# A scale of x per batch, context maxima spread over the steps, and two convolutions in attention's drain

## The chip, the cores and the metric

The kernel runs on one core of one Trainium2 chip. The metric is the device time of one execution in microseconds (us); three executions of the kernel before were timed, and one more was profiled. The engines are TensorE (PE; its weight loads are PEld), VectorE (DVE), ScalarE (ACT), GpSimd (POOL) and SyncE (SP), whose queue issues the DMAs of this kernel in program order.

## The reference

One decoder layer on x of 8 x 256 x 512 (batch, position, channel), with a layer norm after each of three parts:

```python
x = _layernorm(x + _L0_attn_ref(x, q1_w, k1_w, q2_w, k2_w, v_w, o_w, lambda_param))
x = _layernorm(x + _L0_xattn_ref(x, k, fside, ctx, ctx, 8))
x = _layernorm(x + _L0_ffn_ref(x, w1, w3, w2))

# _L0_attn_ref: 16 heads of 32
attn1 = softmax(q1 @ k1.T / sqrt(32)); attn2 = softmax(q2 @ k2.T / sqrt(32))
out = (attn1 - lam * attn2) @ v;  return merge_heads(out) @ o_w.T
# _L0_xattn_ref: kv[i, j] = v[i] * x2[j] inside groups of 8 channels
y = causal_conv(kv, k) + kv * skip;  out[j] = sum_i y[i, j] * x1[i]
# _L0_ffn_ref: the weights rounded to -s, 0, s with s = mean(abs(w))
g = silu(x @ w1q.T) * (x @ w3q.T);  return g @ w2q.T
```

## The kernel before, in words

Exact products of fp32 are made from two f16 halves, hi and lo: three matmuls (hi hi, hi lo, lo hi) each. A value is first multiplied by a power of two taken from the maximum of its tensor, so that its halves fit; the inverse is folded into a later factor. So before anything is split, its tensor's maximum must be known in all partitions.

The function `attention` has one block per engine. Each engine's program is written out by hand, and semaphores join them: an engine goes through its instructions in the order in which they stand.

- *Start.* SP (L369 to L389) loads the filter and lambda rows, the whole of x (four pieces of 1 MB, L372), the weights of q1, k1, q2, k2 and v (1 MB each, L374), and later the output weight, context chunks and, in four rounds, the copies of batch 0's q and k into `stack` (L387), which doubles as the stage of x. VectorE takes the maxima (L1024 to L1031 and `weight_max`, L979), makes the scales in phases (`scale_of`), and writes lo halves; ScalarE writes hi halves. TensorE then projects batch 0.
- *Steps.* `steps` runs step(0, FIRST), six of step(b, FULL) and step(7, LAST), one for each batch, each of 16 slots, one slot per head. In a slot TensorE makes a head's scores (`ps_s`, two buffers), VectorE the row maxima (L844), the reciprocal of the head before and `neg_bias` (L851), ScalarE four exponentials with their sums (L626; the scale is a register loaded once from `score_scale`), POOL the share and ratio of the two softmaxes (L744, L747), VectorE `mixed` (L865). Four slots later TensorE transposes `mixed`, and ScalarE copies it to `mixedT` at the head of a slot (L621). At slots 3, 7, 11 and 15 TensorE multiplies with v (the PV product, L499), waiting for `mixedT`. Between, the steps project the next batch, split the x of the batch after it (`split_x`, L605 and L831, with one scale for all batches), and carry the output projection, residual and layer norm of the batch before.
- *Other work put in slots.* Step 0 holds the output weight's hi half on ScalarE and its lo half on POOL (L775, L777), and the maxima of most of the eight context chunks on VectorE (`CTX_MAX_AT`); step 1 the last two and the context's scale. From there ScalarE multiplies y1's transposes by that scale as it copies them (L607). Each FULL step also loads the next x into `xT`, its load being queued on SP where the step's loads stand (L338).
- *Drain.* The last two heads, the last output projections, the residual and the layer norm of batch 7, and the transposes of y1 on TensorE (L575).

`convolution_feed_forward` then runs 128 units, filter h = unit // 4 of 32: VectorE makes the products of y1 and the context columns (`product`, L1453, two halves of 1024 columns per filter), ScalarE their hi half, POOL their lo half, TensorE the convolution as a Toeplitz matmul (`conv`, L1249), VectorE gates it with rows of the context (`gate`, L1463). The rows of the filter after next are loaded by SP (`load_gate_rows`, L1191) into the two buffers that start out in `x_halves` and `xT`. In the same slots ScalarE rounds the ternary weights (L1339, L1345) and TensorE runs the feed forward of finished rows. SP's loads stand in the order of the units, so one that waits for a ternary weight (`load_pieces`, L1200) holds those behind it.

## Time and profile before

| | |
|---|---|
| three executions | 1066.47 to 1067.44 us, median 1067.1 |
| the profiled execution | 1067.26 us, its span 1065.5 us |
| busy TensorE, VectorE, ScalarE, POOL | 939.9 (88%), 770.8 (72%), 620.2 (58%), 460.6 us (43%) |
| start, to the first matmul | 30.7 us |
| step 0; step 1; a full step; step 7 | 68.1; 57.4; 55.7; 51.9 us |
| drain | 512.5 to 532.3 us |
| convolution and feed forward | 532.3 to 1065.5 us |
| granted TensorE clock, mean | 0.97 |

The windows view gives, for one stretch of the span, its length, each engine's busy time with its number of instructions, the mean granted clock of TensorE, and the DMA engines' share. A timeline row gives start and duration, engine, line, operation, out<-in with shapes, and in brackets how long the engine stood idle before it and what it was released by. A waits row gives who waited for whom: total, number of waits, longest. Times are us unless marked ns, and L numbers are lines of the kernel before.

### The profile page before, as it was taken

To read this page: it belongs to the slowest core of one execution; us is meant where nothing else is said; L and a number is where in the kernel's file an instruction comes from. 1 tells how busy PE (TensorE), PEld (TensorE's weight loads), DVE (VectorE), ACT (ScalarE), POOL (GpSimd) and SP (SyncE) were. 2 spreads that over 40 slices of the span, in tenths; PEclk is the share of its full clock that TensorE was granted. 3 is DMA by queue.
4 is the path that set the end of the run, shared out by engine and by line. 5 is a ranking of instruction groups with operands and counts; after the bars stand their busy time and mean duration, and the time that the engine had idled before them with its cause. 6 is when DMAs were issued, how large, how long until landed. Compare 5 with 4: busy or idle time off the path is not lost. (4 is left out here: it accounts for less than half of the span.)

```text
span 1065.5 us, 20427 instructions
## 1 busy us (share of the span) xinstructions
PE 939.9 (88%) x7237; PEld 655.8 (62%) x7237; DVE 770.8 (72%) x1443; ACT 620.2 (58%) x1739; POOL 460.6 (43%) x806
## 2 busy tenths in 40 slices
PE   0876899999999999986577999999999999999995
PEld 0754667767677777754344566666666666666663
DVE  7986888898989797988555657657575765657554
ACT  0767789999989989987467763323332232332131
POOL 0014323232323232333167645857567575756420
PEclk9998899999999999998788999999999999999998
DMA  9697646665686668672068755534544453454000
GB/s 364 184 176 163 110 66 134 116 134 115 129 161 130 130 119 179 122 170 68 21 184 246 227 133 120 140 92 112 138 129 109 115 143 92 112 135 115 20 12 29
DMA packets 67095, 138.35 MB, mean 130 GB/s; under 512 B 4817, under 2 KB 37649, under 8 KB 61617
## 3 DMA queue, kind: packets, MB, share of 16 engines
q1 hardware_dynamic: 66992, 137.04, 55.1%
q8 instruction: 58, 0.95, 0.4%
q14 instruction: 45, 0.36, 0.1%
HBM read 103.38 MB, written 16.86 MB: 113 GB/s over the span
## 5 line engine op out<-in xcount | busy, mean ns | idle before, releaser
L626 ACT ACTIVATE probs<-ps_s,neg_bias 128x256 f32<-128x256 f32 x512 | 237.2, 482 | 42.2 <-DVE neg_bias L851 41.2
L1249 PE MATMUL ps_c<-w_qkv,prod_hi 128*128 128x512 f16 (+3 forms) x1024 | 218.9, 305 | 14.5 <-DVE gated L1463 7.7
L1398 POOL TENSOR_TENSOR prod_lo<-prod,prod_hi 128x1024 f16<-128x1024 f32 x64 | 140.2, 2195 | 146.2 <-ACT prod_hi L1332 120.8
L844 DVE TENSOR_REDUCE row_max<-ps_s 128x4 f32<-128x1024 f32 x128 | 156.4, 1222 | 60.6 <-PE ps_s L420 59.5
L1292 PE MATMUL ps_h<-y_hi,w_qkv 128*128 128x256 f16 x704 | 158.4, 273 | 0.0
L1292 PE MATMUL ps_h<-y_lo,w_qkv 128*128 128x256 f16 x704 | 158.4, 273 | 0.0
L443 PE MATMUL ps_p<-x_halves,w_qkv 128*128 128x256 f16 x1344 | 156.2, 273 | 1.3 <-DVE qk L857 1.3
L1249 PE MATMUL ps_c<-w_qkv,prod_lo 128*128 128x512 f16 (+3 forms) x512 | 149.5, 305 | 0.0
L1249 PEld LDWEIGHTS ps_c<-w_qkv,prod_hi 128*128 128x128 f16 x1024 | 100.4, 99 | 78.6 <-issue 22.3
L443 PEld LDWEIGHTS ps_p<-x_halves,w_qkv 128*128 128x128 f16 x1344 | 131.6, 98 | 16.5 <-DVE qk L857 1.8
L1500 DVE SCALAR_TENSOR_TENSOR g<-h,ffn_scal,ps_h 128x256 f32<-128x256 f32 x88 | 41.9, 477 | 129.7 <-ACT h L1363 129.7
L1363 ACT ACTIVATE h<-ps_h 128x256 f32<-128x256 f32 x88 | 33.8, 384 | 146.2 <-PE ps_h L1292 146.2
L865 DVE SCALAR_TENSOR_TENSOR mixed<-probs,ratio 128x256 f32<-128x256 f32 x252 | 115.4, 499 | 1.3 <-POOL ratio L747 1.3
L626 ACT ACTIVATION_READ_ACCUMULATOR probs<-ps_s,neg_bias 128x1 f32 x512 | 108.7, 212 | 0.0
L744 POOL TENSOR_SCALAR share<-sums,neg_lam 128x2 f32<-128x2 f32 x128 | 41.4, 323 | 142.3 <-ACT probs L626 141.6
L1332 ACT CAST prod_hi<-prod 128x1024 f16<-128x1024 f32 x64 | 66.8, 1044 | 44.6 <-DVE prod L1453 44.5
L1453 DVE TENSOR_TENSOR prod<-y1T,qk 128x1024 f32<-128x1024 f32 x64 | 85.2, 1333 | 5.8 <-PEq L191 3.6
L420 PE MATMUL ps_s<-stack 96*128 96x256 f16 x512 | 79.9, 279 | 8.7 <-ACT probs L626 6.1
L429 PE MATMUL ps_t<-ident,mixed 128*128 128x128 f32 x496 | 77.9, 281 | 7.6 <-ACT mixedT L621 7.0
L747 POOL TENSOR_TENSOR ratio<-share,inv 128x2 f32<-128x2 f32 x128 | 38.3, 299 | 97.6 <-DVE inv L849 92.6
L621 ACT COPY mixedT<-ps_t 128x512 f32<-128x512 f32 x124 | 74.9, 604 | 8.8 <-PE ps_t L429 7.7
L1292 PEld LDWEIGHTS ps_h<-y_hi,w_qkv 128*128 128x128 f16 x704 | 68.9, 98 | 15.5 <-issue 0.8
(212 smaller groups left out, 1704.5 us busy)
## 6 DMA issues: line engine op xcount, KB each, us to landing
stack<-qk SPq DMA_DIRECT2D x90, 256.0 KB, 6.2
x_halves<-in_ctx_gate SPq DMA_DIRECT2D x16, 1024.0 KB, 9.8
xT<-in_ctx_gate SPq DMA_DIRECT2D x16, 1024.0 KB, 7.1
w_chunk<-in_wffn SPq DMA_DIRECT2D x8, 1056.0 KB, 12.4
toeplitz<-filt_halves_dram SPq DMA_DIRECT2D x8, 1024.0 KB
w_qkv<-toeplitz SPq DMA_DIRECT2D x32, 256.0 KB, 4.5
late_pieces<-in_wpieces SPq DMA_DIRECT2D x7, 768.0 KB, 6.5
y1T<-in_wproj SPq DMA_DIRECT2D x5, 1024.0 KB, 15.4
```

The lines of the kernel that those rows point to most:

```text
L420: ins = pe.matmul(ps_s[:, 2 * (slot % 2) + w, s, :], stack[:, blk, j, 0, w, s * P:s * P + P], stack[:, blk, j, 1, w, :], start=True, stop= ...
L429: ins = pe.matmul(ps_t[:, kb, s * P:s * P + P], mixed[:, h % 2, s, kb * P:kb * P + P], ident[:], start=True, stop=True, is_transpose=True, ...
L443: ins = pe.matmul(ps_p[:, i, :], w4(w, w_at + i)[:, c, blk * P:blk * P + P], x[:, 1 - par, c * S:c * S + S], start=(c == 0 and k == 0), st ...
L621: act.copy(mixedT[:, h % PER_BLK, :, :], ps_t[:]).then_inc(mixedT_ready, 1)
L626: ins = act.activation(probs[:, slot % 4, w, s, :], ps_s[:, 2 * (slot % 2) + w, s, :], ACT.Exp, bias=neg_bias[:, slot % 2, w, s:s + 1], sc ...
L844: dve.tensor_reduce(row_max[:, hp], ps_s[:, 2 * hp:2 * hp + 2], AX, ALU.max).then_inc(max_done, 1)
L865: ins = dve.scalar_tensor_tensor(out=mixed[:, h % 2, s, :], in0=probs[:, h % 4, 1, s, :], scalar=ratio[:, h % 4, s:s + 1], in1=probs[:, h ...
L1249: ins = pe.matmul(ps_c[:, n % 2, mb * P:D], x[:, h % 2, cols].rearrange("p g i j -> p (g i j)"), toep[:, h % TOEP_SLOTS, half, 0:D - mb * ...
L1292: ins = pe.matmul(ps_h[:, n % 2, i, :], ternary[:, c, i, kc * P:kc * P + P], x[:, k % 2, kc, :], start=(kc == 0 and half == 0), stop=(kc = ...
L1332: act.copy(prod_hi[:, h % 2, at], prod[:, h % 2, at]).then_inc(hi_ready, 1)
L1398: pool.tensor_tensor(prod_lo[:, h % 2, at], prod[:, h % 2, at], prod_hi[:, h % 2, at], ALU.subtract).then_inc(lo_ready, 1)
L1453: dve.tensor_tensor(prod[:, h % 2, at], y1T[:, at, h * CH:(h + 1) * CH].unsqueeze(3).broadcast_to([P, half_groups, CH, CH]), cols.unsqueez ...
```

## The change

Four things are moved or added.

1. *x scaled per batch.* Only x(0) is loaded before the weights, 0.5 MB; x(1) comes behind the fourth weight, x(2) and x(3) behind the output weight, x(4) to x(7) between the second and third round of stack copies. x(0) and x(1) live in `xT`, the others in `y1T`. x(0) and x(1) have scales of their own from the start (columns CX, CX1); the maxima of x(2) to x(7) are taken by VectorE in slots 3 to 7 of step 0, turned and spread over the partitions by TensorE (slots 8, 9), and made into scales in slot 10 (`x_scales`). The first splits by them are at slots 11 to 15 of step 0. So `score_scale`, `neg_score_scale` and `attn_unscale` have columns for each batch, the filter and lambda maxima move to the second phase of scales, and the exponentials take their scale from a column of `score_scale` (an operand per partition) instead of a register. The ninth, empty batch of x is gone.
2. *Context maxima spread.* One chunk's maximum in each of steps 1 to 6 (slot 2), two in step 7 (slots 1 and 3), the context's scale in step 7 (slots 4 to 7). The transposes of y1 are copied without a scale; the context columns of each filter are scaled instead, by ScalarE (slot 10 of step 7, then in the convolution's units).
3. *Output weight's lo half* from POOL (two operations a half) to VectorE (one), at slot 14 of step 0 and slot 2 of step 1.
4. *Convolutions 0 and 1 in the drain.* VectorE makes 512 + 512 columns of filter 0's product before mix(14) and 512 of filter 0 with 1024 of filter 1 behind output(2); ScalarE and POOL split them; TensorE runs units 0 and 1 between the last output projection and the transposes of y1. The tiles for it lie in the room of `stack`, the results in the banks of `ps_s`. The convolution's own block starts with the last 512 columns of filter 0, gates 0 and 1, and unit 2.

```diff
-CTX_MAX_AT = ((0, 4), (0, 6), (0, 8), (0, 10), (0, 13), (0, 14), (1, 0), (1, 1))
+FIRST_X_HI_SLOTS, FIRST_X_LO_SLOTS = (11, 12), (13, 15)
+X_MAX_SLOTS, X_ROW_SLOT, X_PUT_SLOT, X_TAKE_SLOT, X_SCALE_SLOT = (3, 4, 5, 6, 7, 7), 8, 9, 9, 10
+CTX_MAX_AT = ((1, 2), (2, 2), (3, 2), (4, 2), (5, 2), (6, 2), (7, 1), (7, 3))
+COLS_SLOT = 10
-OUT_HI_SLOTS, OUT_LO_SLOTS = (6, 10), (7, 11)
+OUT_HI_SLOTS, OUT_LO_AT = (6, 8), ((0, 14), (1, 2))
-PHASES = (slice(CK, CK1 + 1), slice(CQ2, CK2 + 1), slice(CV, CO + 1))
+PHASES = (slice(CX, CK1 + 1), slice(CK, CK2 + 1), slice(CV, CO + 1))
...
+LAST_PAIR = slice(24, 32)
+EARLY = ((0, slice(0, 8)), (0, slice(8, 16)), (0, slice(16, 24)), (1, slice(0, 16)))
...
-            for k in range(X_PIECES):
-                sp.dma_start(x_stage[:, x_piece(k)], d["xT"][:, x_piece(k)]).then_inc(x_loaded[k], 16)
+            load_x(0)
+            load_weight(0)
...
+            stack_copies(1)
+            for n in range(4, B):
+                load_x(n)
+            stack_copies(2)
...
-                                                 bias=neg_bias[:, slot % 2, w, s:s + 1], scale=score_scale[w],
+                                                 bias=neg_bias[:, slot % 2, w, s:s + 1], scale=t["score_scale"][:, 2 * b + w:2 * b + w + 1],
...
-                act.activation(pair[:, 2 * k:2 * k + 2, second, :], ps_g[:].rearrange("p (c s) -> p c s", c=2),
-                               ACT.Copy, scale=t["ctx_scal"][:, 0:1]).then_inc(yT_ready, 1)
+                act.copy(pair[:, 2 * k:2 * k + 2, second, :], ps_g[:].rearrange("p (c s) -> p c s", c=2)).then_inc(yT_ready, 1)
...
+                pe.wait_ge(t["toep_loaded"][0], 16)
+                pe.wait_ge(mixedT_ready, last + 15)
+                pe.wait_ge(t["early_lo"], 1)
+                conv_unit(pe, t, 0).then_inc(t["conv_done"], 1)
+                pe.wait_ge(resid_done, m * SB + 1)
+                pe.wait_ge(t["early_lo"], 2)
+                conv_unit(pe, t, 1).then_inc(t["conv_done"], 1)
...
+                for k in range(4):
+                    pool.wait_ge(t["early_hi"], k + 1)
+                    product_lo(pool, t, *EARLY[k]).then_inc(t["early_lo"], 1)
...
+            def scale_cols(h):
+                act.wait_ge(cols_loaded[h % 2], 16 * (h // 2 + 1))
+                act.activation(ctx_cols[h % 2], ctx_cols[h % 2], ACT.Copy, scale=t["ctx_scal"][:, 0:1]).then_inc(cols_scaled, 1)
...
-                if n < UNITS:
+                if 2 <= n < UNITS:
                     conv(n)
```

VectorE at the start, before (`x_max` are the four pieces of x, `y1T` holds the staged weights, L134 is the first lo half of a weight, for which the first matmul waits):

```order
L1024 TENSOR_REDUCE part_max<-x_rows 32x1
L1026 TENSOR_REDUCE part_max<-lam 128x1
L1027 TENSOR_SCALAR part_max<-part_max 128x1
L1030 TENSOR_REDUCE x_max<-stack 128x1 x4
L1031 TENSOR_REDUCE part_max<-x_max 128x1
L979 TENSOR_REDUCE part_max<-y1T 128x1 x3
L985 TENSOR_SCALAR maxima<-maxima 128x5
...
L979 TENSOR_REDUCE part_max<-y1T 128x1
L1041 SCALAR_TENSOR_TENSOR x_halves<-stack,scale,x_halves 128x512 x2
L134 SCALAR_TENSOR_TENSOR w_qkv<-y1T,scale,w_qkv 128x4x128 x8
```

The same stretch of VectorE in the change:

```order
L1143 TENSOR_REDUCE part_max<-xT 128x1
L1096 TENSOR_REDUCE part_max<-y1T 128x1 x3
L1102 TENSOR_SCALAR maxima<-maxima 128x3
...
L1153 TENSOR_REDUCE part_max<-x_rows 32x1
L1155 TENSOR_REDUCE part_max<-lam 128x1
L1156 TENSOR_SCALAR part_max<-part_max 128x1
L931 SCALAR_TENSOR_TENSOR x_halves<-xT,scale,x_halves 128x512 x2
L1096 TENSOR_REDUCE part_max<-y1T 128x1
L1143 TENSOR_REDUCE part_max<-xT 128x1
L134 SCALAR_TENSOR_TENSOR w_qkv<-y1T,scale,w_qkv 128x4x128 x8
```

Four maxima of x became one of half a piece ahead of the weights; the filter's and lambda's moved behind the first scales, and x(1)'s maximum stands before the first lo half.

VectorE in the drain, before (from mix(14) to the residual):

```order
L934 SCALAR_TENSOR_TENSOR mixed<-probs,ratio 128x256 x2
L950 RECIPROCAL inv<-sums 128x4
L934 SCALAR_TENSOR_TENSOR mixed<-probs,ratio 128x256 x2
L942 SCALAR_TENSOR_TENSOR o_whole<-ps_o,scale,inv_rows 128x256
L945 TENSOR_TENSOR o_lo<-o_whole,o_hi 128x256
L942 SCALAR_TENSOR_TENSOR o_whole<-ps_o,scale,inv_rows 128x256
```

And in the change (`stack_room<-y1T,qk` is a piece of the product, `qk` holding the context columns):

```order
L212 TENSOR_TENSOR stack_room<-y1T,qk 128x512 x2
L1043 SCALAR_TENSOR_TENSOR mixed<-probs,ratio 128x256 x2
L1065 RECIPROCAL inv<-sums 128x4
L1043 SCALAR_TENSOR_TENSOR mixed<-probs,ratio 128x256 x2
L1051 SCALAR_TENSOR_TENSOR o_whole<-ps_o,scale,inv_rows 128x256
L1054 TENSOR_TENSOR o_lo<-o_whole,o_hi 128x256
L212 TENSOR_TENSOR stack_room<-y1T,qk 128x512
L212 TENSOR_TENSOR stack_room<-y1T,qk 128x1024
L1051 SCALAR_TENSOR_TENSOR o_whole<-ps_o,scale,inv_rows 128x256
```

Two products moved ahead of mix(14) and two between the outputs of the last two head groups; the residual and layer norm follow as before.

ScalarE at the head of the convolution's block, before (`w_qkv` takes the ternary weights, `prod_hi` is a product's hi half):

```order
L1332 CAST prod_hi<-prod 128x1024 x2
L1389 TENSOR_LOAD ffn_scal
L1339 ACTIVATE rounded<-w_chunk,round_at,inv_mean 128x512
L1332 CAST prod_hi<-prod 128x1024
L1339 ACTIVATE rounded<-w_chunk,round_at,inv_mean 128x512
L1345 ACTIVATE w_qkv<-rounded,round_at 128x512
L1332 CAST prod_hi<-prod 128x1024
L1339 ACTIVATE rounded<-w_chunk,round_at,inv_mean 128x512
L1345 ACTIVATE w_qkv<-rounded,round_at 128x512
L1339 ACTIVATE rounded<-late_pieces,round_at,inv_mean 128x512
L1345 ACTIVATE w_qkv<-rounded,round_at 128x512
```

And in the change (L217 is the hi half):

```order
L217 CAST stack_room<-stack_room 128x512
L1505 TENSOR_LOAD ffn_scal
L1453 ACTIVATE rounded<-w_chunk,round_at,inv_mean 128x512 x2
L1459 ACTIVATE w_qkv<-rounded,round_at 128x512
L217 CAST stack_room<-stack_room 128x1024
L1453 ACTIVATE rounded<-w_chunk,round_at,inv_mean 128x512
L1459 ACTIVATE w_qkv<-rounded,round_at 128x512
L1453 ACTIVATE rounded<-late_pieces,round_at,inv_mean 128x512
L1459 ACTIVATE w_qkv<-rounded,round_at 128x512
```

A hi half of 512 columns and one of 1024 stand before the third ternary weight, where there were four of 1024; the rest now lies in the drain.

## Rows read from the trace of the kernel before

**Rows 1.** Windows, by stage: length; busy PE, PEld, DVE, ACT, POOL; clock, DMA, GB/s.

```profile
56.50:124.60 68.10, 50.59 (x396) 37.49 (x394) 50.97 (x101) 49.73 (x167) 22.08 (x40) 0.91 0.78 140
...
182.00:237.70 55.70, 51.99 (x450) 40.41 (x449) 48.20 (x102) 50.48 (x174) 17.22 (x55) 1.00 0.65 125
...
460.60:512.50 51.90, 37.84 (x248) 23.38 (x247) 42.44 (x102) 43.00 (x156) 19.21 (x55) 0.84 0.47 109
...
600.00:1065.50 465.50, 450.55 (x3322) 297.00 (x3319) 287.94 (x477) 152.43 (x279) 264.63 (x337) 0.99 0.42 107
```

**Rows 2.** Timeline of VectorE and TensorE, 0 to 31 us: start, duration, instruction.

```profile
2.73 0.81 DVE L1024 TENSOR_REDUCE part_max<-x_rows 32x1 f32<-32x640 f32 x1 [1.87 <-DMA x_rows<-in_filt]
...
7.45 2.29 DVE L1030 TENSOR_REDUCE x_max<-stack 128x1 f32<-128x2048 f32 x1 [2.92 <-DMA stack<-in_xT]
...
15.03 2.29 DVE L1030 TENSOR_REDUCE x_max<-stack 128x1 f32<-128x2048 f32 x1 [0.21 <-DMA stack<-in_xT]
...
24.95 0.17 DVE L986 TENSOR_SCALAR pow<-maxima 128x5 int32<-128x5 int32 x1
...
30.72 22.56 PE L587 MATMUL ps_s<-x_halves,w_qkv 128*128 128x256 f16 x192 [30.72 <-DVE w_qkv L134]
```

**Rows 3.** TensorE's waits in step 0 (72-90, 90-107, 107-124.6): total, times, longest.

```profile
PE ps_t L429 <- ACT mixedT L621: 4.4, 1, 4.4
PE ps_o L499 <- ACT mixedT L621: 3.2, 1, 3.2
...
PE ps_o L499 <- ACT mixedT L621: 2.9, 1, 2.9
...
PE ps_o L499 <- ACT mixedT L621: 3.6, 1, 3.6
```

**Rows 4.** ScalarE's waits in the whole of step 0.

```profile
ACT probs L626 <- DVE neg_bias L851: 8.8, 11, 1.7
ACT x_halves L605 <- DMA xT<-in_xT: 5.7, 1, 5.7
```

**Rows 5.** The tile rounded: ACTIVATE with one and with two pointer operands, ns min/median/max.

```profile
L1345 ACT ACTIVATE w_qkv<-rounded,round_at x33: 707/709/719, 539.6 to 644.5; 128x512 f16<-128x512 f32 x33
...
L1339 ACT ACTIVATE rounded<-late_pieces,round_at,inv_mean x21: 805/814/821, 545.6 to 640.2; 128x512 f32<-128x512 f32 x21
```

**Rows 6.** ScalarE's waits in step 3, four heads from 237.6 and from 264.9.

```profile
ACT probs L626 <- DVE neg_bias L851: 1.5, 4, 0.4
...
ACT probs L626 <- DVE neg_bias L851: 0.3, 1, 0.3
```

**Rows 7.** ScalarE's waits in step 7.

```profile
ACT probs L626 <- DVE neg_bias L851: 4.4, 11, 0.8
```

**Rows 8.** Timeline of the drain, VectorE and TensorE.

```profile
512.99 0.88 DVE L934 SCALAR_TENSOR_TENSOR mixed<-probs,ratio 128x256 f32<-128x256 f32 x2 [2.06 <-PE ps_t L529]
...
528.26 2.00 PE L575 MATMUL ps_s<-ident,y 128*128 128x128 f32 x8 [5.73 <-DVE y L972]
```

**Rows 9.** Chain of waits at the convolution's start: start, us, what.

```profile
532.31 1.24 DVE prod L1453
...
534.69 2.14 POOL prod_lo L1398
...
536.97 3.37 PE ps_c L1249 x12
...
541.05 2.01 DVE prod L1453
...
546.38 0.62 ACT w_qkv L1345
...
549.79 13.94 DMA x_halves<-in_ctx_gate
```

**Rows 10.** Timeline of SP's queue at the convolution's start.

```profile
534.01 0.93 SPq L1202 DMA_DIRECT2D late_pieces<-in_wpieces  x2
```

**Rows 11.** The page's DMA issues: KB each, median us to landing.

```profile
late_pieces<-in_wpieces SPq DMA_DIRECT2D x7, 768.0 KB, 6.5
```

More of the change, by code:

```diff
@@ L45 @@
 ROUND_AT = 1.5 * 2.0 ** 23
[L47 to L48 removed]
+CX, CQ1, CK1, CK, CLAM, CX1, CQ2, CK2, CV, CO = range(10)
+W_COL = (CQ1, CK1, CQ2, CK2, CV, CO)
+NMAX = 10
 def wait(eng, sem, value):
@@ L177, with conv_unit, product_part, product_hi @@
 STACK_HALVES = (slice(0, 3, 2), slice(0, 4, 3), slice(1, 3))
-PHASES = (slice(CK, CK1 + 1), slice(CQ2, CK2 + 1), slice(CV, CO + 1))
+PHASES = (slice(CX, CK1 + 1), slice(CK, CK2 + 1), slice(CV, CO + 1))
 def gate_source(d, h):
     return bass.AP(tensor=d["ctx_gate"].tensor, offset=h * 2 * CH * B // 2 * D, ap=[[B // 2 * D, 2 * CH], [0, CH], [1, B // 2 * D]])
+LAST_PAIR = slice(24, 32)
+EARLY = ((0, slice(0, 8)), (0, slice(8, 16)), (0, slice(16, 24)), (1, slice(0, 16)))
+def conv_unit(pe, t, n):
+    h, bp = n // (B // 2), n % (B // 2)
+    for mb in range(KC):
+        cols = slice(2 * (bp * KC + mb), 2 * (bp * KC + mb) + 2)
+        for k, (x, half) in enumerate(((t["prod_hi"], 0), (t["prod_hi"], 1), (t["prod_lo"], 0))):
+            ins = pe.matmul(t["ps_s"][:, n % 2, mb * P:D], x[:, h % 2, cols].rearrange("p g i j -> p (g i j)"),
+                            t["toep"][:, h % TOEP_SLOTS, half, 0:D - mb * P],
+                            start=(mb == 0 and k == 0), stop=(mb == KC - 1 and k == 2), skip_group_check=True)
+    return ins
+def product_part(dve, t, h, at):
+    n = at.stop - at.start
+    rows = t["y1T"][:].rearrange("p q (c r s) -> p (q c r) s", c=KC // 2, r=2)[:, at, h * CH:(h + 1) * CH]
+    cols = t["ctx_cols"][h % 2].rearrange("p (g j) -> p g j", j=CH)[:, at]
+    return dve.tensor_tensor(t["prod"][:, h % 2, at], rows.unsqueeze(3).broadcast_to([P, n, CH, CH]),
+                             cols.unsqueeze(2).broadcast_to([P, n, CH, CH]), ALU.mult)
+def product_hi(act, t, h, at):
+    return act.copy(t["prod_hi"][:, h % 2, at], t["prod"][:, h % 2, at])
+def product_lo(pool, t, h, at):
+    return pool.tensor_tensor(t["prod_lo"][:, h % 2, at], t["prod"][:, h % 2, at], t["prod_hi"][:, h % 2, at], ALU.subtract)
 def attention(nc, t, d):
@@ L235, in attention @@
         w_loaded = [sem(f"w_loaded{i}") for i in range(6)]
-        x_loaded = [sem(f"x_all_loaded{k}") for k in range(X_PIECES)]
-        x_piece = lambda k: slice(k * (B * KC * S // X_PIECES), (k + 1) * (B * KC * S // X_PIECES))
+        x_loaded = [sem(f"x_loaded{n}") for n in range(B)]
+        x_at = lambda n: xT[:, n, :] if n < 2 else t["y1T"][:, n, :]
+        scale_of_x = lambda n: t["scale"][:, (CX, CX1)[n]:(CX, CX1)[n] + 1] if n < 2 else x_scale[:, n - 2:n - 1]
+        xmax_done, x_row_done, x_put_chain, x_put, x_take_done, x_scales_ready, x_chain = (
+            sem("xmax_done"), sem("x_row_done"), sem("x_put_chain"), sem("x_put"), sem("x_take_done"), sem("x_scales_ready"), sem("x_chain"))
         filt_loaded, lam_loaded = sem("filt_loaded"), sem("lam_loaded")
@@ L341, in step @@
                 for blk in range(NBLK):
-                    if now == FIRST and blk == 2:
-                        load_ctx(CTX_CHUNKS - 1)
+                    if (b, blk) in CTX_LOAD_AT:
+                        load_ctx(CTX_LOAD_AT.index((b, blk)))
                     if now == LAST and blk == 1:
@@ L664, in step @@
                         y1T_copy(m - 1, 1)
+                    if now == LAST and slot == COLS_SLOT:
+                        act.wait_ge(ctx_scale_ready, 1)
+                        for h in range(2):
+                            act.wait_ge(t["cols_loaded"][h], 16)
+                            act.activation(t["ctx_cols"][h], t["ctx_cols"][h], ACT.Copy, scale=t["ctx_scal"][:, 0:1]).then_inc(t["cols_scaled"], 1)
                     if now["project"] and slot in SUM_SLOTS:
@@ L684, in drain @@
                 copy_mixed(13, ps_p[:])
+                for k in range(2):
+                    act.wait_ge(t["early_prod"], k + 1)
+                    product_hi(act, t, *EARLY[k]).then_inc(t["early_hi"], 1)
                 o_high(2)
@@ L690, in drain @@
                 o_high(3)
+                for k in range(2, 4):
+                    act.wait_ge(t["early_prod"], k + 1)
+                    product_hi(act, t, *EARLY[k]).then_inc(t["early_hi"], 1)
                 for k in range(2):
@@ L734, in _ @@
             act.wait_ge(unscaled, 1)
-            score_scale = [load_scale(f"score_scale{w}", t["score_scale"][0:1, w:w + 1]) for w in range(2)]
             steps(act, step, drain)
@@ L1562, in step @@
                     g_of(*at)
-            product(0, 0)
-            product(0, 1)
+            product_part(dve, t, 0, LAST_PAIR).then_inc(prod_ready, 3)
+            gate(0)
+            gate(1)
             ch = Chain(dve, const_chain)
```

335 lines of the change are left out of this document (190 added, 145 removed).

## The prediction

> **What bounds the kernel now.** I read the windows view first, stage by stage, because an average over the span would mix four kinds of work. The reader should see [rows 1] that from 600 us on TensorE is busy 450.55 of 465.50 us: nothing the change does there can count. Attention is different. A full step (one batch) lasts 55.70 us with TensorE busy 51.99 and ScalarE 50.48, so two engines are nearly full and each waits for the other a little. Step 0 lasts 68.10 with the same work, 12.4 us more; step 7 lasts 51.90 with no engine above 43.00. Then I read the timeline of the start, the waits of step 0 and of one full step, and the chain of waits over the convolution's start, because there the order of loads decides. The profiled execution took 1067.26 us (span 1065.5 and 1.8 around it), 0.16 above the median; the sum is made against 1067.26. Less than 0.2%, 2.1 us, can't be told from no change.
>
> **The start, -6.4.** TensorE begins at 30.72 us, waiting for VectorE's first weight half [rows 2]. Before that come 4 MB of x, whose maxima start at 7.45 (first MB) and 15.03 (fourth): 2.53 us per MB. The change puts 0.5 MB of x ahead of the weights in their place: 3.5 x 2.53 = 8.9 us. The filter and lambda rows also leave the front; VectorE idled 2.92 us before the first MB, of which I give them 1.0. Against that, two things move between the scales and the first weight half: the filter's maximum (0.81) with lambda's two small operations (0.17 each and gaps, together 0.5), and x(1)'s maximum, half of a 2.29 us row, 1.15. So the first matmul comes 9.9 - 1.3 - 1.2 = 7.4 earlier. Between it and the first scores the scale of the second phase has grown by about five operations of 0.2 us: -1.0. Net **-6.4**; between -5.0 (the filter rows cost nothing and some loads arrive late) and -7.4.
>
> **Step 0, -8.2.** TensorE waits there 4.4 and 3.2 us for mixedT around 83 us, because ScalarE stood 5.7 us before its split of x(2), whose load is queued on SP behind all the stack copies [rows 3, 4]. In the change x(2) and x(3) are loaded ahead of the stack copies and split at slots 11 to 15, so the wait goes; an ordinary PV wait of 0.9 remains (a full step's four share TensorE's 3.7 us of idling): -6.7. The waits of 2.9 and 3.6 later in the step [rows 3] stand next to POOL's lo half of the output weight (L775, L777), two long operations during which POOL can make no ratio. With that on VectorE I bring both down to 1.2: -4.1. New on VectorE are one weight half (1.2, half of the 2.29 us row for half the columns), ten small scale operations and two more around TensorE's transposition of the x maxima (12 x 0.2 = 2.4; such a one is 0.17 and a gap [rows 2]), and a wait for that round trip of some 0.3; six x maxima take the place of six context maxima of the same size. VectorE is idle 17 of 68 us, so I charge two thirds of 3.9: +2.6. Sum **-8.2**, between -3 (VectorE's new work all on the path and half of the later waits stay) and -12 (ScalarE's own floor, 49.73 + 6.4 = 56.1). The new pointer operands, below, are covered here by 8.8 us of ScalarE idling [rows 4].
>
> **Steps 1 to 6, +5.3.** This part speaks against the change. All 512 exponentials take their scale from a column instead of a register: a second pointer operand. The trace has one pair of equal tiles: ACTIVATE with a bias column 709 ns, with bias and scale columns 814 ns [rows 5]: 0.105 us each, 64 per step, 6.7; I take 6.4 (0.10). The copies of y1T lose their pointer, -0.3. ScalarE would have 50.48 + 6.1 = 56.6 us of work in a step of 55.70: +0.9 at the least. What it waits for neg_bias can absorb the rest: of four heads, 16 exponentials, +1.6 meets 1.5 us of waiting in the best stretch and 0.3 in the worst [rows 6], that is +0.1 to +1.3 per stretch. Since two score buffers let slack move from one stretch to the next I take 1.1 a step, near the floor. Steps 2 to 5: 4.4. Step 6 loses the split of a ninth, unused batch of x (two operations like the 709 ns row), so +0.3. Step 1 loses two context maxima and their scale chain on VectorE and has more waiting to absorb: +0.6. Sum **+5.3**; between 0 (the pointer is read during the instruction before) and 36 (nothing is absorbed). The one context maximum per step, 1.2 us, goes into VectorE's idle time of 7.5 a step. The Trainium skill, page "ScalarE: Activation LUTs", section "What ACT_TABLE_LOAD costs", gives about 93 ns for each such operand; by it the floor would be +0.5 and the steps some 2 us less than I say; the row decides.
>
> **Step 7, +2.9.** The same 6.4 meets 4.4 of waiting [rows 7]: +2.0. ScalarE also scales two tiles of context columns (half the columns of the 709 ns row, 0.4 each), and VectorE takes two context maxima and their scale chain in slots 1 to 7, where it is 42.44 of 51.90 busy: +0.9. Bounds 0 and +7.
>
> **Drain, +0.5.** VectorE makes two products of 512 columns where it idled 2.06 us [rows 8], two more while it waits for the last heads' PV. TensorE runs convolutions 0 and 1 in the 5.73 us in which it waited for the layer norm's y. One took 3.4 us where TensorE came from standing [rows 9]; here it comes from the projections, so I expect less, and two at 3.4 would stand out by 1.1. The transposes behind them (2.00 us) come from no idling then: -1.0 at most. POOL's four subtractions run beside VectorE: the product took 2.01 us beside one and 1.24 alone [rows 9], and I expect two operations on the path so stretched: +1.5. Bounds -1 and +4.
>
> **Convolution's start, -5.1.** The chain runs product, hi, lo, convolution, and then, the point that matters, to ScalarE's third ternary weight (ends 547.00), SP's queue behind it, and the gate rows of the third filter: 13.94 us from 549.79, for which VectorE and then TensorE stand [rows 9]. The two early convolutions by themselves win little: they lie in front of that transfer. But ScalarE's rounding no longer waits for the product behind gate 0. Its third weight is then held by the piece that SP issues at 534.01, 1.7 us after the start [rows 10]: 6.5 to landing [rows 11], two operations of 0.81 and 0.62 behind it, so 9.6 us after the start instead of 14.7: **-5.1**. Bounds -1 (SP or the queue holds it as before) and -9.
>
> **The sum**: -6.4 - 8.2 + 5.3 + 2.9 + 0.5 - 5.1 = -11.0, **1056.3 us**; its own range, from the smaller bounds of several terms at once, is 1052 to 1061.
>
> **Rivals.** (1) *The pointer is free*: it is fetched while the accumulator read of the exponential before is running. Then the 5.3 of steps 1 to 6 and 2.0 of step 7 go: 1049.0. For it: each exponential is followed by such a read; against it: in [rows 5] the price shows in an instruction's own time. Trainium skill, same section: back-to-back ACTIVATEs overlap by about 93 ns, which would hide it; no row here shows such an overlap of an exponential. (2) *Slower: ScalarE becomes the bound*. A later exponential delays the sums, the ratio, mixed and so mixedT, and TensorE, which waits at every PV product, passes that on to the next scores; then no waiting absorbs anything: 6.1 in each of six steps, 6.4 in step 7, and step 0 wins only 5: 27.0 more, 1094.3. It decides the sign from 3.0 us per step on (the other terms win 19.2, and seven steps eat that and 2.1 more). For it: the 50.48 of 55.70; against it: the waits of [rows 6, 7], which are ScalarE's own slack. (3) *The convolution's start wins nothing*, because the gate rows' 13.94 is a full queue and not an issue that comes late: 1061.4. (4) *Drain lock*: POOL's subtractions hold VectorE's mix(15) and the residual for their whole length, 1.07 and 2.14: +3.2, 1059.5. For it: the 2.01 against 1.24 of [rows 9]. The Trainium skill, "SBUF — State Buffer", section "Who interferes with whom", says that a VectorE operation with two inputs in SBUF and a GpSimd one that reads SBUF exclude each other for a whole instruction; those rows agree, since 0.77 of a 2.14 us subtraction is what was left of it. (5) *Step 0 stays bound by VectorE*, -3 instead of -8.2: 1061.5.
>
> **How the numbers follow.** Forecast 0.42; free pointer 0.20; ScalarE's bound 0.06; nothing at the convolution's start 0.12; lock 0.10; VectorE in step 0 0.10. The range 1047 to 1064 leaves out rival 2, the lower part of rival 1, and the cases where (3) and (5) come together with a larger loss in the steps. Faster by over 0.2%: the forecast and four rivals, less 0.06 for such sums that end near 1066: 0.88. Same 0.05; slower 0.07.
>
> **What would show it.** Right: the first matmul near 23 us; no wait of ScalarE for x in step 0, and a step 0 of about 60 us; exponentials of 0.58 us and full steps of 56.6 to 57; no convolution of filter 0's first two units after the drain; the gate rows issued some 10 to 12 us after the convolution's start. Wrong: exponentials still at 0.48 (rival 1); full steps of 59 and more with ScalarE full (rival 2); a chain that still ends in the gate rows at the old distance (rival 3); mix(15) or the residual of over 1 us (rival 4).

## The result and the profile after

The change makes the kernel slower by 0.3%: ratio 1.0031 (95% interval 1.0017 to 1.0045), median 1069.89 us against 1067.09 of the kernel before in the same comparison. Its twenty executions lie further apart (1064.96 to 1076.14 us) than those of the kernel before (1065.63 to 1071.02), so one trace stands for one execution only. The profiled execution took 1069.88 us, span 1068.1, 2.6 more than before. The forecast was 1056.3.

Since the span splits at the first row maximum of each step, at the start of the convolution's block and at single gates, the two traces can be laid side by side (differences in us, from the starts of the row maxima and gates in both timelines):

| stretch | before | after | difference | forecast |
|---|---|---|---|---|
| start, to the first row maximum | 56.49 | 51.23 | -5.3 | -6.4 |
| step 0 | 68.10 | 63.46 | -4.6 | -8.2 |
| steps 1 to 6, together | 335.96 | 341.10 | +5.1 | +5.3 |
| step 7, first to last row maximum | 47.40 | 54.19 | +6.8 | +2.9 |
| drain, to the convolution's block | 24.36 | 25.30 | +0.9 | +0.5 |
| block's start to the first gate of filter 2 | 31.50 | 26.49 | -5.0 | -5.1 |
| from there to the gate of unit 22 | 38.02 | 38.52 | +0.5 | 0 |
| units 22 to 26 | 16.90 | 21.57 | +4.7 | 0 |
| the rest | | | -0.5 | 0 |

Steps 1 to 6, the drain and the convolution's start came near their forecast. Step 0 won 3.6 less, step 7 lost 3.9 more, and a stretch for which nothing was forecast, units 22 to 26, lost 4.7. Together with 1.1 at the start that is 13.3 of the distance of 13.6.

The windows view of the changed kernel (columns as in [rows 1]; steps 0 and 2, and step 7 to its last row maximum):

```profile
51.20:114.70 63.50, 50.68 (x399) 38.82 (x398) 54.15 (x115) 54.40 (x167) 12.06 (x35) 0.93 0.80 140
171.70:228.50 56.80, 51.95 (x450) 40.35 (x449) 49.11 (x103) 55.23 (x174) 17.64 (x54) 1.00 0.65 122
455.80:510.00 54.20, 36.55 (x223) 22.07 (x221) 44.09 (x108) 44.87 (x144) 17.56 (x52) 0.81 0.44 104
```

In a full step TensorE's work is unchanged, 51.95 us, and ScalarE's has grown from 50.48 to 55.23 of 56.80. ScalarE is now the fuller of the two, though not without a pause. Its waits for neg_bias in these two steps, before and after (total, times, longest):

```profile
ACT probs L626 <- DVE neg_bias L851: 4.5, 11, 0.7
```

```profile
ACT probs L691 <- DVE neg_bias L948: 1.4, 5, 0.4
```

From the gate of unit 22 to that of unit 26, before and after:

```profile
601.80:618.70 16.90, 16.90 (x133) 11.68 (x132) 10.06 (x17) 12.69 (x20) 11.08 (x8) 1.00 0.90 260
```

```profile
600.30:621.90 21.60, 18.72 (x133) 12.23 (x132) 9.93 (x18) 13.21 (x21) 11.95 (x12) 0.92 0.72 207
```

TensorE was busy all through this stretch. Now it stands idle for 2.9 us of it, and the same 133 matmuls keep it busy 1.8 us longer, at a granted clock of 0.92.

The exponentials in the view of the tile probs (ns min/median/max), before and after:

```profile
L626 ACT ACTIVATE probs<-ps_s,neg_bias x512: 464/476/560, 57.9 to 511.5; 128x256 f32<-128x256 f32 x171
```

```profile
L691 ACT ACTIVATE probs<-ps_s,neg_bias,score_scale x512: 552/565/725, 52.8 to 514.1; 128x256 f32<-128x256 f32 x171
```

The second pointer operand costs 89 ns by the medians, 93 ns by the page's busy sums ((284.7 - 237.2) / 512) and 100 ns by its means (582 - 482).

TensorE's two longest waits in step 0 of the changed kernel:

```profile
PE ps_o L555 <- ACT mixedT L686: 6.9, 3, 3.6
PE ps_g L570 <- DVE x_spread L883: 3.0, 1, 3.0
```

ScalarE's wait for x [rows 4] is gone, as the change means it to be, and the 4.4 of [rows 3] with it. In its place stands x_spread: TensorE transposes the row of x's maxima in slot 8 and then, at the end of slot 9, waits for VectorE, which reaches the row only behind its own slot 9. Step 7 has the same with the context's maximum, in the timeline of TensorE:

```profile
475.77 0.49 PE L476 MATMUL ps_s<-stack_room 96*128 96x256 f16 x3
476.09 0.60 PE L485 MATMUL ps_t<-ident,mixed 128*128 128x128 f32 x4
479.42 0.38 PE L577 MATMUL ps_p<-ctx_row,ones 1*128 1x1 f32 x2 [2.72 <-DVE ctx_row L1027]
```

The loss at units 22 to 26 shows in the chain of waits (start, us, what):

```profile
599.61 6.62 DMA qk<-in_ctxf
606.23 0.02 issue
606.26 0.51 ACT qk L1446
606.76 0.02 issue
606.78 1.28 ACT L1477
608.07 0.01 issue
608.08 0.39 ACT h L1477
608.47 0.02 issue
608.49 0.04 DVE g L1612
...
608.89 0.69 DVE gated L1575
609.58 0.05 issue
609.63 3.35 PE ps_s L201 x12
```

L1446 is the new scaling of a filter's context columns. ScalarE stands 3.16 us for their load:

```profile
606.26 0.51 ACT L1446 ACTIVATE qk<-qk,ctx_scal 128x256 f32<-128x256 f32 x1 [3.16 <-DMA qk<-in_ctxf]
```

Behind the scaling in ScalarE's program stands the silu of the feed forward (L1477, with the load of its table, 1.28 us), behind that on VectorE its product g and then the gate of unit 23, and behind the gate TensorE's convolution 25. It took 3.35 us; the next ones, a few us later, take 1.63. So the wait costs twice here, once as a wait and once in matmuls at the lower clock. The same order does not always cost as much. Two kernels below keep it, the one with registers alone and the one with later round trips. In their profiles this load took 4.7 us instead of 6.62, ScalarE waited 1.2, TensorE's granted clock stayed at 1.00, and the stretch took 18.3 us, 1.4 more than before. Why the load took longer in the one case is open.

The convolution's start went as forecast in its mechanism: SP issued the gate rows of filter 2 at 548.06, 12.8 us after the block's start (17.5 before, [rows 9]), and they took 13.63. ScalarE's third ternary weight ended 9.9 us after the start, where 9.6 was forecast.

### The profile page after: what moved, and what is told of

Same layout as the page of the kernel before. It is cut to its first block and busy times, and to the rows that moved or that the text cites. A ratio compares the mean times of both kernels' runs of the same rounds, so it can differ in the third digit from the quotient of the medians.

```text
span 1068.1 us, 20454 instructions
## 1 busy us (share of the span) xinstructions
PE 942.6 (88%) x7240; PEld 657.5 (62%) x7240; DVE 772.0 (72%) x1462; ACT 671.2 (63%) x1771; POOL 446.2 (42%) x804
## 5 line engine op out<-in xcount | busy, mean ns | idle before, releaser
L691 ACT ACTIVATE probs<-ps_s,neg_bias,score_scale 128x256 f32<-128x256 f32 x512 | 284.7, 582 | 21.0 <-DVE neg_bias L948 20.0
L201 PE MATMUL ps_s<-w_qkv,stack_room 128*128 128x512 f16 (+3 forms) x1536 | 233.5, 305 | 17.4 <-DVE gated L1575 17.3
L201 PEld LDWEIGHTS ps_s<-w_qkv,stack_room 128*128 128x128 f16 x1536 | 145.1, 99 | 108.4 <-issue 19.7
L221 POOL TENSOR_TENSOR stack_room<-stack_room 128x1024 f16<-128x1024 f32 (+1 forms) x66 | 139.1, 2112 | 151.0 <-ACT stack_room L217 123.7
L1477 ACT ACTIVATE h<-ps_h 128x256 f32<-128x256 f32 x88 | 33.7, 382 | 143.8 <-PE ps_h L1403 143.8
L691 ACT ACTIVATION_READ_ACCUMULATOR probs<-ps_s,neg_bias,score_scale 128x1 f32 x512 | 113.3, 221 | 0.0
L212 DVE TENSOR_TENSOR stack_room<-y1T,qk 128x1024 f32<-128x1024 f32 (+1 forms) x66 | 85.4, 1297 | 14.0 <-ACT qk L1446 10.7
L217 ACT CAST stack_room<-stack_room 128x1024 f16<-128x1024 f32 (+1 forms) x66 | 66.9, 1017 | 40.0 <-DVE stack_room L212 39.9
L476 PE MATMUL ps_s<-stack_room 96*128 96x256 f16 x512 | 80.4, 281 | 10.9 <-ACT probs L691 6.4
L1403 PEld LDWEIGHTS ps_h<-y_hi,w_qkv 128*128 128x128 f16 x704 | 68.9, 98 | 15.5 <-issue 0.8
L1403 PEld LDWEIGHTS ps_h<-y_lo,w_qkv 128*128 128x128 f16 x704 | 68.9, 98 | 14.4
L555 PE MATMUL ps_o<-mixedT,v 128*32 128x256 f32 x496 | 35.8, 407 | 41.7 <-ACT mixedT L686 41.7
```

Source lines behind the costliest of these rows:

```text
L201: ins = pe.matmul(t["ps_s"][:, n % 2, mb * P:D], x[:, h % 2, cols].rearrange("p g i j -> p (g i j)"), t["toep"][:, h % TOEP_SLOTS, half, 0 ...
L212: return dve.tensor_tensor(t["prod"][:, h % 2, at], rows.unsqueeze(3).broadcast_to([P, n, CH, CH]), cols.unsqueeze(2).broadcast_to([P, n, ...
L221: return pool.tensor_tensor(t["prod_lo"][:, h % 2, at], t["prod"][:, h % 2, at], t["prod_hi"][:, h % 2, at], ALU.subtract)
L476: ins = pe.matmul(ps_s[:, 2 * (slot % 2) + w, s, :], stack[:, blk, j, 0, w, s * P:s * P + P], stack[:, blk, j, 1, w, :], start=True, stop= ...
L691: ins = act.activation(probs[:, slot % 4, w, s, :], ps_s[:, 2 * (slot % 2) + w, s, :], ACT.Exp, bias=neg_bias[:, slot % 2, w, s:s + 1], sc ...
L1403: ins = pe.matmul(ps_h[:, n % 2, i, :], ternary[:, c, i, kc * P:kc * P + P], x[:, k % 2, kc, :], start=(kc == 0 and half == 0), stop=(kc = ...
```

## The experiments

**Order on ScalarE in the convolution's slots** (changed kernel):

```diff
-                if u % PAIRS_B == COLS_AT and n // PAIRS_B + 2 < FILTERS:
-                    scale_cols(n // PAIRS_B + 2)
                 if (at := chunk_at(n, 0)) is not None:
                     silu(*at)
+                if u % PAIRS_B == COLS_AT and n // PAIRS_B + 2 < FILTERS:
+                    scale_cols(n // PAIRS_B + 2)
```

> The changed kernel with one order swapped on ScalarE in the convolution's slots: the scaling of the context columns stands behind the silu of the slot, not ahead of it. Theory (ScalarE's queue: the scaling waits 3.2 us for its DMA, and the silu behind it holds VectorE's g, the next gate and TensorE): units 22 to 26 keep the lead of 1.5 us that they had, the 4.7 us lost there go, and the time falls by 3.5 to 4.7 us, to about 1065.5. Rival (the product itself, which also waits for the scaled columns, is what comes late; or the columns' load is late in any order): the loss stays above 3 us and the time stays within 1 us of the changed kernel.

Measured: 1065.78 us, ratio to the kernel before 0.9996 (0.9983 to 1.0009). At unit 22 this run is 1.59 ahead of the kernel before, at unit 26 still 1.59. In ScalarE's timeline the same columns are now scaled behind the silu, and it does not wait:

```profile
603.07 1.28 ACT L1477 ACT_TABLE_LOAD   x1
604.36 0.38 ACT L1477 ACTIVATE h<-ps_h 128x256 f32<-128x256 f32 x1
604.64 0.50 ACT L1446 ACTIVATE qk<-qk,ctx_scal 128x256 f32<-128x256 f32 x1
```

The theory holds: one instruction in the wrong place of a queue cost 4.7 us in the profiled execution, and 3.7 by the two ratios. With it moved, the change can't be told from the kernel before.

**The scale of the exponentials in registers** (changed kernel; two registers for each of two batches in turn, loaded in slot 8 of the step before):

```diff
-     bias=neg_bias[:, slot % 2, w, s:s + 1], scale=t["score_scale"][:, 2 * b + w:2 * b + w + 1],
+     bias=neg_bias[:, slot % 2, w, s:s + 1], scale=score_scale[par][w],
...
+                    if n < B and slot == 8:
+                        load_scales(n)
```

> The changed kernel with the exponentials' scale in a register again, two registers for each of two batches in turn, loaded in slot 8 of the step before. Theory (the second pointer operand costs 0.10 us in each of 512 exponentials, and a full step has become ScalarE's): exponentials of 0.48 us, steps 2 to 6 back from 56.83 to 55.7 to 55.9 us each, step 7 shorter by 2 to 4 us, in all 8 to 11 us less: about 1060. Rival (the longer steps come from VectorE, which got a context maximum in each): exponentials of 0.48 us but steps still above 56.4, and less than 4 us in all.

Measured: 1060.62 us, ratio 0.9949 (0.9929 to 0.9969). The profiled execution, 1056.81, is the fastest of the seven. Its windows of step 2 and of units 22 to 26:

```profile
170.80:226.50 55.70, 51.99 (x450) 40.35 (x449) 49.21 (x103) 50.46 (x174) 17.18 (x55) 1.00 0.67 125
...
590.70:609.00 18.30, 17.38 (x135) 11.82 (x134) 10.53 (x17) 13.17 (x21) 10.95 (x8) 1.00 0.84 240
```

All six steps take 55.7 us or a little less, 7.2 us less together, and step 7 51.09 instead of 54.19. VectorE's context maximum per step, 49.21 against 48.20 of busy time, is hidden, so the rival falls. ScalarE's busy time in step 2 is 4.8 less than with the operand, 75 ns for each of the 64 exponentials.

**The same operand alone, in the kernel before**:

```diff
-     bias=neg_bias[:, slot % 2, w, s:s + 1], scale=score_scale[w],
+     bias=neg_bias[:, slot % 2, w, s:s + 1], scale=t["score_scale"][:, w:w + 1],
```

> The kernel before with one edit: the exponentials read their scale from the column of score_scale. Theory (pointer price alone, 0.10 us, absorbed by ScalarE's waits but for about 1.1 us a step): step 0 longer by less than 1, steps 1 to 6 by 1.0 to 1.3 each, step 7 by 2 to 4: 8 to 12 us, about 1077. Rival (nothing absorbed): 6.4 us a step, 45 us or more. Other rival (covered): under 3 us.

Measured: 1082.68 us, ratio 1.0150 (1.0133 to 1.0167), 15 us more, above the 8 to 12 of the theory and far from both rivals. Steps 4 to 6 are 56.7, as expected; steps 2 and 3 are 58.3 and 58.5. Windows of steps 2 and 4:

```profile
186.20:244.50 58.30, 53.60 (x450) 41.27 (x449) 47.60 (x102) 55.41 (x174) 17.12 (x54) 0.97 0.62 119
...
303.00:359.70 56.70, 52.01 (x451) 40.39 (x450) 47.65 (x103) 55.24 (x175) 17.64 (x54) 1.00 0.70 141
```

ScalarE and VectorE do the same in both; the step with a granted clock of 0.97 is 1.6 us longer, and TensorE 1.6 us busier. The price is thus about 1.0 us a step and 1.6 more in a step in which TensorE falls to its lower clock. Step 0 is 2.4 us longer than in the kernel before, step 7 2.6 and the drain 1.4.

**The two round trips one slot later** (changed kernel):

```diff
-X_SCALE_SLOT = ..., 8, 9, 9, 10
+X_SCALE_SLOT = ..., 8, 9, 10, 11
-CTX_SUM_SLOT, CTX_ROW_SLOT, CTX_PUT_SLOT, CTX_TAKE_SLOT, CTX_SCALE_SLOT = 4, 5, 6, 6, 7
+CTX_SUM_SLOT, CTX_ROW_SLOT, CTX_PUT_SLOT, CTX_TAKE_SLOT, CTX_SCALE_SLOT = 4, 5, 6, 7, 8
```

> The changed kernel with the take matmuls of x's maxima and of the context's maximum one slot later on TensorE, and the scales one slot later on VectorE (and step 0's splits of x at slots 12 to 15). Theory (TensorE stands 3.0 us in step 0 and 2.7 us in step 7 for VectorE's reduction of the row it has just transposed): both waits go below 0.5 us, step 0 is 61 us instead of 63.5, step 7 shorter by 2 to 3: in all 4 to 5.5 us less, about 1065. Rival (TensorE has slack there, and the wait for mixedT behind it only moves): the two waits go and the next waits for mixedT grow by as much, under 1.5 us in all.

Measured: 1069.43 us, ratio 1.0024 (1.0006 to 1.0041): not to be told from the changed kernel. TensorE's waits for mixedT in its step 0:

```profile
PE ps_o L555 <- ACT mixedT L686: 9.0, 3, 3.6
...
PE ps_t L485 <- ACT mixedT L686: 1.2, 1, 1.2
```

The wait for x_spread is gone; those for mixedT are 3.3 longer. Step 0 even took 66.28 (granted clock 0.89), step 7 53.16 instead of 54.19. The rival holds in step 0 and mostly in step 7: a wait on TensorE that stands in front of another one was worth little by itself.

**Without the maxima of x** (columns behind the silu; batches 2 to 7 take the scale of x(1)):

```diff
-                ch.then(dve.tensor_scalar(unscale, ps_g[:, P:P + LATE_X], 1e-30, None, ALU.max))
+                ch.then(dve.tensor_scalar(unscale, maxima[:, CX1:CX1 + 1].broadcast_to([P, LATE_X]), 1e-30, None, ALU.max))
...
-                    if now == FIRST and slot in X_MAX_SLOTS:
...
```

> The changed kernel with the columns scaled behind the silu, in which batches 2 to 7 take the scale of x(1): their six maxima on VectorE, their transposition and spreading on TensorE and the two operations between are left out (the ten small operations that make the scales stay). Theory (step 0 kept 8 us over a full step because VectorE's and TensorE's new work there stands on the path): step 0 goes from 63.5 to 58 to 60, the time falls by 3.5 to 5.5 us to about 1061. Rival (step 0 is held by mixedT and ScalarE, as the run with later take matmuls let one think): step 0 above 62, under 1.5 us less.

Measured: 1067.24 us, ratio 0.9984 (0.9970 to 0.9998), not to be told from the run with them (0.9996). Its step 0, and TensorE's two longest waits in it:

```profile
51.10:114.00 62.90, 50.03 (x397) 37.84 (x395) 47.58 (x107) 54.26 (x167) 12.46 (x35) 0.93 0.82 142
```

```profile
PE ps_o L555 <- ACT mixedT L677: 5.3, 3, 2.2
PE ps_t L485 <- ACT mixedT L677: 3.6, 1, 3.6
```

VectorE has 6.6 us less to do than in the changed kernel, and the step is 62.84 us long, against 63.46 there at the same granted clock of 0.93. So the maxima of x and their round trip hardly hold step 0: the wait for x_spread is gone, and those for mixedT are 2.0 longer. VectorE's other new work there, the small scale operations and the half of the output weight, stayed in this run and is not tested.

**Without the early convolutions** (columns behind the silu; filter 0's products, halves and convolutions back in the convolution's block, the pieces of part 4 taken out of the drain on all four engines):

```diff
-                conv_unit(pe, t, 0).then_inc(t["conv_done"], 1)
...
-                if 2 <= n < UNITS:
+                if n < UNITS:
                     conv(n)
...
-            product_part(dve, t, 0, LAST_PAIR).then_inc(prod_ready, 3)
-            gate(0)
-            gate(1)
+            product(0, 0)
+            product(0, 1)
```

> The changed kernel with the columns scaled behind the silu and without the early convolutions: products, halves and convolutions of filter 0 are all in the convolution's block, as before. Theory (their work stood ahead of the third ternary weight on ScalarE, which holds SP's gate rows; the drain pays under 1 us for it): the drain is 0.5 to 1 us shorter, the first gate of filter 2 comes 4 to 5 us later after the block's start, in all 3 to 4.5 us more than the 1065.8 of the run with the columns behind the silu, about 1069.5. Rival (gate rows are bound by their transfer): the first gate of filter 2 at the same distance, and 1065 us or less.

Measured: 1072.63 us, ratio 1.0031 (1.0017 to 1.0045), by the ratios 3.7 us above the 0.9996 with them. The chain of waits of its convolution's start:

```profile
538.27 1.24 DVE stack_room L212
...
552.32 0.61 ACT w_qkv L1437
...
555.85 13.12 DMA x_halves<-in_ctx_gate
...
569.05 0.70 DVE gated L1553
```

From 538.27 to that gate are 30.78 us; with the early convolutions, and the columns in the same place, 26.20. The transfer takes 13 us in both, and is issued 17.6 us after the block's start here. The theory holds: the convolutions' own time was not the gain, but that two of the four hi halves ahead of the third ternary weight left ScalarE's queue, and with them the wait for VectorE's product behind gate 0. The drain is not shorter without them (25.47 against 25.32), which the theory had at 0.5 to 1.

**Both edits together**: columns behind the silu and registers, each as above.

> The changed kernel with both edits: the context columns scaled behind the silu, and the exponentials' scale in registers. Theory (two independent losses, one per slot of attention, one in the convolution's slots): steps of 55.7, no loss at units 22 to 26, 1055 to 1058 us, below the kernel before by about 10. Rival (the edits share the same slack; the early end of the steps is lost again in the convolution's start, whose loads then come later against it): 1060 or more.

Measured: 1054.56 us, ratio 0.9884 (0.9854 to 0.9913), a little below the theory's range. Steps of 55.7, start of step 0 at 50.96, first gate of filter 2 26.6 us after the block's start. So the change without its two mistakes is 1.2% faster than the kernel before. That this is near the time forecast for it with them is chance: steps 1 to 6 are 2.1 us shorter here, where 5.3 more was said, and step 0 5.7 shorter, where 8.2 was said.

**Both edits, and the context's take matmul later in step 7**, the second half of the round trips' edit.

> As the run with both edits, and in step 7 alone the take matmul of the context's maximum a slot later on TensorE. Theory (TensorE's 2.7 us wait is on the path in step 7): 1 to 2.5 us less than with both edits. Rival (a full wait for mixedT follows and takes it): within 0.5 us of it.

Measured: 1055.85 us, ratio 0.9874 (0.9857 to 0.9890); step 7 takes 50.64 to its last row maximum against 50.52. Nothing was won, as the rival had it, but not by its mechanism. The wait of 2.7 is gone. TensorE's waits for the exponentials rise from 5.5 to 7.4 us, a wait of 1.1 for the residual appears, and those for mixedT rise only from 3.5 to 4.1.

**Both edits, and step 7's two context maxima in slot 10 of steps 5 and 6**:

```diff
-CTX_MAX_AT = (..., (5, 2), (6, 2), (7, 1), (7, 3))
+CTX_MAX_AT = (..., (5, 2), (5, 10), (6, 2), (6, 10))
```

> The kernel with both edits (columns behind the silu, scale in registers), and the two context maxima of step 7 taken in slot 10 of steps 5 and 6 instead, their loads a step earlier. With registers step 7 still takes 50.5 us from its first to its last row maximum, 3.1 over the kernel before. Theory (VectorE's two maxima of 1.2 us in slots 1 and 3 of step 7 are on the path there): step 7 shorter by 1.5 to 2.4, steps 5 and 6 unchanged at 55.7. Rival (what is left in step 7 is the chain of the context's scale and its round trip): step 7 within 0.7 of 50.5.

Measured: 1055.10 us, ratio 0.9875 (0.9859 to 0.9892), step 7 50.72. The rival holds: the two maxima cost nothing in step 7.

**The same, and no chain of the context's scale in step 7**:

```diff
-                dve.wait_ge(ctx_all_done, 1)
...
+                ch.then(dve.memset(scale, 128.0))
```

> The run with the two maxima in steps 5 and 6, and in step 7 the chain of the context's scale left out: the maximum of the maxima, its transposition, spreading and the operations between are gone, and the scale is a constant (128) written by two small operations. Of the context's work only the scaling of the first two filters' columns on ScalarE stays in step 7. Theory (what is left of step 7's growth is this chain with its round trip): from first to last row maximum 47.5 to 48.7 us, as in the kernel before (47.4) with 0.9 for the columns. Rival (it is something that every variant of the change has there, TensorE's clock or the order of the last projections): 49.7 or more.

Measured: 1051.34 us, ratio 0.9851 (0.9830 to 0.9872). Its step 7, and that of the run with the chain:

```profile
448.00:495.60 47.60, 33.89 (x222) 20.53 (x220) 40.47 (x101) 39.38 (x142) 17.44 (x52) 0.84 0.51 120
```

```profile
448.80:499.50 50.70, 35.73 (x223) 21.67 (x222) 41.40 (x105) 39.45 (x142) 17.83 (x52) 0.82 0.49 112
```

47.51 us to the last row maximum, as in the kernel before (47.40). So the chain with its round trip is 3.2 us of step 7, though only 1.0 of VectorE's time (eight operations of 1.3 us where three of 0.3 are left).

**Both edits and another order at the start**: the score scales' small operations on VectorE behind the sixth lo half of q and k, ScalarE's sums of the first feed-forward chunk behind the fifth hi half.

```diff
-            score_unscale()
             pair_lo(4)
...
             pair_lo(5)
+            score_unscale()
```

> The kernel with both edits, and at the start the score scales' small operations on VectorE moved behind the fifth and sixth lo halves of q and k, and the sums of the first feed-forward chunk on ScalarE behind the fifth hi half. Theory (the stack copies, for which TensorE stands 4.4 us after the first projection, are issued when VectorE has the fifth lo half, and these operations stand before it): the first stack copy is issued 1.5 to 2 us earlier, the first row maximum comes at 49.0 to 49.6 instead of 51.0. Rival (the copies are bound by their transfer and the x loads beside them): first row maximum within 0.5 of 51.0.

Measured: 1053.99 us, ratio 0.9869 (0.9853 to 0.9886). The first stack copy is issued at 40.21 instead of 41.49, the first row maximum comes at 50.29 instead of 50.96: between theory and rival, and not to be told from the run without it by its time.

**All of these** (without the constant scale):

> All edits of the two runs before together with both edits: the sum of what they give, 1.5 to 4.5 us below the 1054.6 of both edits if both theories hold, no difference if both rivals do.

Measured: 1052.26 us, ratio 0.9857 (0.9840 to 0.9873), 2.3 below both edits by the medians, with intervals that overlap. By itself one of the two edits gave nothing (1055.10) and the other 0.6, so the 2.3 is not shown to be their sum. It is the fastest that computes all of the reference, 1.4% below the kernel before.

## Why the prediction was wrong, step by step

**The steps that failed** are three. The first is "nothing the change does there can count" about the stretch from 600 us on. With it the change's scaling of context columns in the convolution's units was given no price; it cost 4.7 us in the profile and 3.7 by the ratios. The second is step 0, where the later waits for mixedT were to come down to 1.2 each and the round trip of x's maxima to cost 0.3: TensorE waits 6.9 and 3.0 us there. The third is step 7, whose two terms of 2.0 and 0.9 measured 3.1 to 3.7 and 3.2. Each of the six terms of the sum lies within its own bounds, step 7 at its bad end. No term held the 4.7.

Thirty operations of 0.5 us on an engine with time to spare looked free. What counts is what such an operation waits for (here a load, 3.16 us) and what is queued behind it (the silu, and through VectorE's gate, TensorE). The run with the two swapped shows it.

**Start, -6.4, was -5.3.** The first matmul came at 23.32, 7.4 earlier, as worked out. Then TensorE waited 4.4 us for the stack copies instead of 2.6, because VectorE's lo half that releases them came 17.3 us after the first matmul instead of 15.5. Of this, 0.95 is a wait of VectorE for ScalarE's hi half of the filter, which the kernel before does not have. The order of operations ahead of the copies explains 0.7 by the run with another order.

**Step 0, -8.2, was -4.6.** The wait for x went, as forecast. That the later waits for mixedT would come down to 1.2 was wrong: three of them together are 6.9, and with the round trip's 3.0 they make 9.9, where the four of [rows 3] made 14.1. Rival 5, VectorE as the bound, is not borne out: leaving out x's maxima there shortens the step by 0.6. What sets this step is open. Part of its length is TensorE's clock. The same code of step 0 took 63.46, 64.94 and 65.95 us in the changed kernel and the runs with the columns behind the silu and without early convolutions, with granted clocks of 0.93, 0.89 and 0.89. In the first two of these TensorE's waits are the same and it is busy 50.64 and 52.12 us, which is the whole difference. The operand was nearly covered there, as forecast: at like clocks registers shorten the step by 0.6 (62.85 at 0.93) to 0.9 (64.09 at 0.89).

**Steps 1 to 6, +5.3, was +5.1.** This was right in sign and in the mechanism that part of the operand's price goes into ScalarE's waits for neg_bias. That the size came out is in part luck. Steps 2 to 6 are 1.1 longer each; but step 1 is 0.45 shorter where +0.6 was said, and in step 6 only +0.3 was said. Nor was the floor of ScalarE's own work what the prediction had. Its busy time in a step rose by 4.75 us and not by 6.1, to 55.23, which is less than the 55.70 of a step before; but it still idles 1.6 us, where the prediction left it next to nothing. The two misses cancel. The price of one operand was 89 to 100 ns, and not the 105 that the row of another tile gave; the sum took 100. The Trainium skill, "ScalarE: Activation LUTs", section "What ACT_TABLE_LOAD costs", has about 93 ns; the trace agrees. Rival 1, a free operand, is refuted by the run with registers and by the distance from one exponential's start to the next, 0.45 us before (246.62 and 247.07 in step 3) and 0.54 after (237.52 and 238.06). The overlap that the prediction found in no row is in the timeline before, where an exponential starts 0.1 us before the accumulator read in front of it ends, but it does not hide the price. Rival 2's full loss did not come either.

**Step 7, +2.9, was +6.8.** Both parts were mis-sized. The operand cost 3.1 to 3.7 (runs with registers) where 2.0 was said; the context's work 3.2 where 0.9 was said, and not through its two maxima, which cost nothing, but through the chain: TensorE makes a row, VectorE reduces it, TensorE takes it after a wait of 2.72, and the scores of the next head stand behind that.

**Drain, +0.5, was +0.9.** What the 0.9 is stays open. The operand in the last heads is likely: alone in the kernel before it adds 1.4, and in the six runs with both edits the drain took 24.47 to 24.71 us, with the early convolutions in it, against 24.36. But in the run with registers alone it took 25.65. Rival 4 did not come: mix(15) took 0.97 us before and after. (Of the subtraction that the prediction read beside the 2.01 us product, 0.9 us was left and not 0.77: it ran to 541.97.) POOL's subtractions did stretch VectorE's early products (2.78 us for 1536 columns that take 1.8 in the run with both edits), but TensorE's two convolutions followed the projections without a wait.

**Convolution's start, -5.1, was -5.0**, and by the mechanism given: without early convolutions the gate comes 4.6 later. Rival 3 is refuted. But the lead was gone by unit 26 for the reason above.

Had the column scaling stood behind the silu, the forecast would still have missed by over 9 us, and called a kernel faster that can't be told from the one before: steps 0 and 7 alone make 7.5 of it. The range left out the side that came, since each term's bad end was taken by itself and the scaling, for which no row was sought, had no bad end at all.

## What to carry to other kernels

For each added instruction list three things, however short it is: what it waits for, what stands behind it on its engine, and who waits for that. A small operation that waits for a load belongs behind the work that others wait for, or on the engine that consumed the load before (the second was not tried here). An operand that costs 0.09 us is worth a look where it is issued 64 times in a step whose engine has 5 us to spare.

## What was not expected of the hardware

After some waits TensorE comes back at its lower clock, and the same tiles take longer for some us. In the timeline of step 0 of the changed kernel, ahead of and behind the wait of 3.56 us:

```profile
75.06 0.60 PE L476 MATMUL ps_s<-stack_room 96*128 96x256 f16 x4
...
79.66 1.07 PE L555 MATMUL ps_o<-mixedT,v 128*32 128x256 f32 x16 [3.56 <-ACT mixedT L686]
...
81.14 1.06 PE L476 MATMUL ps_s<-stack_room 96*128 96x256 f16 x4
...
86.17 0.60 PE L476 MATMUL ps_s<-stack_room 96*128 96x256 f16 x4
```

The scores of one head took 0.60 us, then 1.06, then 0.60 again: 2.4 and 1.2 GHz (the granted clock is 0.50 from 80.7 to 84.0 us and 1.00 before and behind). One such stretch costs TensorE 1.5 us in step 0 (52.12 against 50.64 us busy, above), 1.6 in step 2 of the kernel before with the operand, and 1.8 in units 22 to 26. It does not follow every wait. Steps 2 and 4 of the kernel before with the operand have the same waits on TensorE:

```profile
PE ps_o L499 <- ACT mixedT L621: 4.7, 4, 1.9
```

Yet the granted clock is 0.97 in the one and 1.00 in the other. That is how a step of the same code can be 1.6 us longer than another, and why one step is too little to judge an edit by. What decides whether the clock falls is not shown.
